# Expert 0's first item in plain float32, expert 1's weights split by VectorE

## The edit

Expert 0's first item is computed from the raw weights, one plain float32 matmul in place of three, with the gathered rows copied once (no high and low parts of the rows or of the hidden layer). Expert 0's weights are no longer split ahead. Expert 1's are split in group 0: rounded by ScalarE in batches 0 to 2, the low parts subtracted by VectorE in batches 2 and 3. GpSimd's subtractions are gone from groups 0 and 3 and from the first item. The weights of expert 2 are loaded once the first item has read expert 0's.

```diff
-            for par in range(2):
-                sp.dma_start(w1_raw[par][:], w1_v[par]).then_inc(w_in[par], 16)
+            for par in (1, 0):
+                sp.dma_start(w1_raw[par][:], w1_v[par]).then_inc(w1_in[par], 16)
...
+            sp.wait_ge(first_h_ps, FC)
+            load_w1(2, 0)
+            sp.wait_ge(y_ps, 1)
+            load_w2(2, 0)
...
             def first_item():
...
+                for f in range(FC):
+                    if f == 5:
+                        rank_group(NU - 1)
+                    if f >= 4:
+                        pe.wait_ge(first_h_act, f - 3)
                     for c in range(DC):
...
+                        m = pe.matmul(ps[:, HB[f % 4], 0:ITEM], w1_raw[0][:, c, f * P:(f + 1) * P], x_raw[:, c, :],
+                                      start=(c == 0), stop=(c == DC - 1))
+                    m.then_inc(first_h_ps, 1)
                 turn_item(2)
                 counts()
-                pe.wait_ge(lo2_done, 1)
                 for f in range(FC):
-                    if f == 6:
+                    if f == 3:
                         place_ids(NU)
...
                     for half in range(2):
-                        y = ps[:, PT + half, 0:D]
-                        h_hi_f, h_lo_f = (h[:, f, half * P:(half + 1) * P] for h in (hT_hi, hT_lo))
-                        pe.matmul(y, h_lo_f, w2_hi[0][:, f, :], start=(f == 0), stop=False)
-                        pe.matmul(y, h_hi_f, w2_lo[0][:, f, :], start=False, stop=False)
-                        m = pe.matmul(y, h_hi_f, w2_hi[0][:, f, :], start=False, stop=(f == FC - 1))
+                        m = pe.matmul(ps[:, PT + half, 0:D], h_raw[:, f, half * P:(half + 1) * P], w2_raw[0][:, f, :],
+                                      start=(f == 0), stop=(f == FC - 1))
...
@@ scalar
-                    if start and u > 0:
-                        act.wait_ge(w_in[0], 32)
-                        round_quarters(0, [2, 3] if u == 3 else [u - 1])
-                    if last and u < 3:
-                        act.wait_ge(w_in[1], 32)
-                        round_quarters(1, [[0], [1, 2], [3]][u])
-                    if last and u == 0:
...
-                        act.dma_start(w1_raw[0][:], w1_v[2]).then_inc(w_in[0], 16)
-                        act.dma_start(w2_raw[0][:], w2_v[2]).then_inc(w_in[0], 16)
+                    if start and u < 3:
+                        round_quarters(1, [[0, 1], [2], [3]][u])
@@ vector
+                    elif u >= 2:
+                        for j in ([0, 1] if u == 2 else [2, 3]):
+                            low_quarter(0, 1, j)
@@ gpsimd
-                    if isinstance(q, int) and q == 0 and u > 0:
-                        for j in ([2, 3] if u == 3 else [u - 1]):
-                            low_quarter(0, j)
-                    if last and u in (1, 2):
-                        for j in ([0] if u == 1 else [1, 2, 3]):
-                            low_quarter(1, j)
...
-            pool.tensor_tensor(xT_lo[:], x_raw, xT_hi[:].bitcast(F32), ALU.subtract).then_inc(xt_sb, 1)
...
-            for j in range(FC // 2):
-                two = slice(j * 2, j * 2 + 2)
-                pool.wait_ge(h_hi, j + 1)
-                pool.tensor_tensor(hT_lo[:, two, :], h_chunk[:, j % 2 * 2:j % 2 * 2 + 2, :],
-                                   hT_hi[:, two, :].bitcast(F32), ALU.subtract).then_inc(h_sb, 1)
```

More of the change, by code:

```diff
@@ L210, in build_xattn_moe @@
         x_raw = oT_sb[:].rearrange("p g n -> p (g n)").rearrange("p (c n) -> p c n", c=DC)
+        h_raw = pT[:].rearrange("p g j n -> p (g j n)").rearrange("p (f n) -> p f n", f=FC)
         x_in = [sem("x_of_batch_0_loaded"), sem("x_of_group_0_loaded"), sem("other_x_loaded")]
@@ L273, in build_xattn_moe @@
         early_s = sem("first_rows_listed")
-        x_raw_s = sem("first_item_copied")
         run_s = sem("totals_done")
@@ L278, in build_xattn_moe @@
         lists = sem("lists_ready")
-        w_in = [sem("ffn_weights0_loaded"), sem("ffn_weights1_loaded")]
+        w1_in = [sem("ffn_w1_0_loaded"), sem("ffn_w1_1_loaded")]
+        w2_in = [sem("ffn_w2_0_loaded"), sem("ffn_w2_1_loaded")]
+        first_h_ps = sem("first_item_hidden_in_psum")
+        first_h_act = sem("first_item_gelu_done")
         idx_s = sem("gather_indices_copied")
@@ L333, in _ @@
             sp.dma_start(x_all[:, U:, :], x_v[:, U:, :]).then_inc(x_in[2], 16)
-            for par in range(2):
-                sp.dma_start(w1_raw[par][:], w1_v[par]).then_inc(w_in[par], 16)
-                sp.dma_start(w2_raw[par][:], w2_v[par]).then_inc(w_in[par], 16)
+            for par in (1, 0):
+                sp.dma_start(w1_raw[par][:], w1_v[par]).then_inc(w1_in[par], 16)
+                sp.dma_start(w2_raw[par][:], w2_v[par]).then_inc(w2_in[par], 16)
             sp.dma_start(b2_bc[:], b2.partition_broadcast(P)).then_inc(b2_in, 16)
@@ L361, in _, with load_w1, load_w2 @@
             store_cw(NU - 1)
+            def load_w1(e, par):
+                sp.dma_start(w1_raw[par][:], w1_v[bass.ds(e, 1)].rearrange("o p c f -> (o p) c f")
+                             ).then_inc(w1_in[par], 16)
+            def load_w2(e, par):
+                sp.dma_start(w2_raw[par][:], w2_v[bass.ds(e, 1)].rearrange("o p c d -> (o p) c d")
+                             ).then_inc(w2_in[par], 16)
+            sp.wait_ge(first_h_ps, FC)
+            load_w1(2, 0)
+            sp.wait_ge(y_ps, 1)
+            load_w2(2, 0)
             sp.wait_ge(x1_out, NB * 16)
@@ L367, in _ @@
             sp.wait_ge(gat, 96)
[L369 to L373, removed]
             with sp.Fori(0, NE // 2 - 2) as pair:
                 for i in range(2):
-                    sp.wait_ge(lo1_done, pair * 2 + (i + 2))
-                    sp.wait_ge(lo2_done, pair * 2 + (i + 2))
-                    load_weights(pair * 2 + (i + 3), 1 - i)
+                    sp.wait_ge(lo1_done, pair * 2 + (i + 1))
+                    load_w1(pair * 2 + (i + 3), 1 - i)
+                    sp.wait_ge(lo2_done, pair * 2 + (i + 1))
+                    load_w2(pair * 2 + (i + 3), 1 - i)
             for i in range(2):
-                sp.wait_ge(lo1_done, NE - 2 + i)
-                sp.wait_ge(lo2_done, NE - 2 + i)
-                load_weights((NE - 1 + i) % NE, 1 - i)
+                sp.wait_ge(lo1_done, NE - 3 + i)
+                load_w1((NE - 1 + i) % NE, 1 - i)
+                sp.wait_ge(lo2_done, NE - 3 + i)
+                load_w2((NE - 1 + i) % NE, 1 - i)
             sp.wait_ge(lists, 1)
@@ L601, in _ @@
             chunks = pe.alloc_register("pe_chunks")
-            pe.reg_mov(chunks, FC)
+            pe.reg_mov(chunks, 0)
             pairs = pe.alloc_register("pe_pairs")
-            pe.reg_mov(pairs, FC // 2)
+            pe.reg_mov(pairs, 0)
             def turn_item(k):
@@ L648, in first_item @@
             def first_item():
-                def high(f):
-                    for c in range(DC):
[L652 to L668, removed]
-                    if f == 6:
[L670 to L673, removed]
+                pe.wait_ge(xt_hi, 1)
+                pe.wait_ge(w1_in[0], 16)
@@ new lines, in first_item @@
+                pe.wait_ge(w2_in[0], 16)
+                for f in range(FC):
[3 more added lines that the diff above has]
+                        pe.wait_ge(first_h_act, f - 3)
+                    for c in range(DC):
+                        m = pe.matmul(ps[:, HB[f % 4], 0:ITEM], w1_raw[0][:, c, f * P:(f + 1) * P], x_raw[:, c, :],
+                                      start=(c == 0), stop=(c == DC - 1))
+                    m.then_inc(first_h_ps, 1)
@@ L674, in first_item @@
                 turn_item(2)
                 counts()
-                pe.wait_ge(lo2_done, 1)
                 for f in range(FC):
-                    if f == 6:
+                    if f == 3:
                         place_ids(NU)
-                    if f % 2 == 0:
-                        pe.wait_ge(h_sb, f // 2 + 3)
+                    pe.wait_ge(first_h_act, f + 1)
                     for half in range(2):
-                        y = ps[:, PT + half, 0:D]
-                        h_hi_f, h_lo_f = (h[:, f, half * P:(half + 1) * P] for h in (hT_hi, hT_lo))
-                        pe.matmul(y, h_lo_f, w2_hi[0][:, f, :], start=(f == 0), stop=False)
-                        pe.matmul(y, h_hi_f, w2_lo[0][:, f, :], start=False, stop=False)
-                        m = pe.matmul(y, h_hi_f, w2_hi[0][:, f, :], start=False, stop=(f == FC - 1))
+                        m = pe.matmul(ps[:, PT + half, 0:D], h_raw[:, f, half * P:(half + 1) * P], w2_raw[0][:, f, :],
+                                      start=(f == 0), stop=(f == FC - 1))
@@ L695, in item @@
                 turn_item(k + 1)
-                pe.wait_ge(lo2_done, phase + 1)
+                pe.wait_ge(lo2_done, phase)
                 pe.wait_ge(y_s, k + 1)
@@ L715, in _ @@
             first_item()
-            pe.wait_ge(lo1_done, 2)
+            pe.wait_ge(lo1_done, 1)
```

(80 more changed lines are left out.)

## What the kernel has to compute

```
x = x + attention(layernorm(x), ctx)        # x, ctx: 16 x 128 x 256; 16 heads of 16
z = layernorm(x)                            # 2048 tokens
gate = softmax(z @ Wg + bg); top 2 of 8 experts, weights rescaled to sum 1
for e in range(8):
    h = gelu(z @ W1[e] + b1[e])             # 256 -> 1024
    y = h @ W2[e] + b2[e]                   # 1024 -> 256
    output += y * combine_w[..., e]
x = x + output
```

## The kernel as it stood

| what | value |
|---|---|
| device time of the profiled execution | 443.27 us |
| its span in the trace | 441.5 us |
| busy: TensorE / VectorE / ScalarE / GpSimd | 89% / 68% / 54% / 47% |
| 22 to 66 us (group 0): TensorE, VectorE, GpSimd busy, granted clock | 40.27, 27.36, 22.53 us of 44; 0.99 |
| 66 to 98 us (group 1) granted clock | 0.91 |
| 139 to 174 us (group 3): the same | 27.78, 30.18, 13.11 us of 35; 0.86 |
| 174 to 206.5 us (expert 0's first item, expert 1's first product): the same | 25.70, 22.24, 14.62 us of 32.5; 0.84 |
| 217 to 441 us (other items): TensorE busy, granted clock | 208.47 us of 224; 0.98 |
| value projection (two plain float32 matmuls of 256 columns, recorded as four) at 11.88 us, before the clock rose | 1.71 us |

### Its profile

How to read it: one execution, slowest core, us unless ns; L and a number is a source line. 1 busy time by engine, 2 the same in 40 slices (tenths; PEclk the granted TensorE clock), 3 DMA queues, 4 the chain that set the end, 5 groups by cost and what they waited for, 6 DMA issues and landing times.

```text
span 441.5 us, 12805 instructions
## 1 busy us (share of the span) xinstructions
PE 395.1 (89%) x4380; PEld 368.6 (83%) x4381; DVE 300.4 (68%) x821; ACT 238.5 (54%) x506; POOL 207.0 (47%) x259
## 2 busy tenths in 40 slices
PE   3899989989999966788999998999999998999990
PEld 3787779878888845678998998989999998999990
DVE  5467546777787888477656956959495866775550
ACT  3367664556666742354545745748373844744440
POOL 4255451111111362444647656666656564674553
PEclk9999997999999996599999999999999999999996
DMA  7971111111111601201873373171728132122330
GB/s 218 380 254 39 37 38 38 37 44 48 57 36 28 215 25 32 68 3 33 238 233 50 53 222 49 29 235 33 234 33 241 20 51 46 29 48 41 48 48 4
DMA packets 33031, 39.91 MB, mean 90 GB/s; under 512 B 6684, under 2 KB 29160, under 8 KB 32872
## 3 DMA queue, kind: packets, MB, share of 16 engines
q1 hardware_dynamic: 22592, 26.94, 18.4%
q0 software_dynamic: 8448, 10.16, 12.9%
q10 hardware_dynamic: 1960, 2.41, 1.7%
HBM read 31.03 MB, written 10.03 MB: 93 GB/s over the span
## 4 chain that ended last, share of the span: by engine, by line
PE 59%; DVE 16%; issue 10%; DMA 5%; POOL 4%; ACT 2%; POOLq 1%; DVEq 1%; ACTq 0%
PE ps L627 7%; PE ps L628 7%; PE ps L632 7%; PE ps L643 6%; PE ps L644 6%; PE ps L645 6%; DVE negmax L986 4%; DMA out<-yw,put_idx 3%; PE ps L475 2%; PE ps L466 2%; PE ps L442 2%; PE ps L612 2%; PE ps L448 2%; PE ps L481 2%; PE ps L457 1%
## 5 line engine op out<-in xcount | busy, mean ns | idle before, releaser
L895 ACT ACTIVATE h_chunk<-ps,bias_now 128x256 f32<-128x256 f32 x160 | 75.2, 474 | 103.9 <-PE ps L632 91.2
L627 PE MATMUL ps<-xT_hi,w_hi 128*128 128x256 f32 x320 | 82.9, 281 | 5.5 <-issue 5.3
L1520 POOL DMA_INDIRECT out<-yw,put_idx x44 | 75.2, 1709 | 23.3 <-issue 16.6
L628 PE MATMUL ps<-xT_hi,w_lo 128*128 128x256 f32 x320 | 82.1, 279 | 0.0
L643 PE MATMUL ps<-w_hi,hT_lo 128*128 128x256 f32 x280 | 80.4, 287 | 0.6 <-DVE hT_lo L1382 0.3
L644 PE MATMUL ps<-w_lo,hT_hi 128*128 128x256 f32 x280 | 78.1, 279 | 0.0
L645 PE MATMUL ps<-w_hi,hT_hi 128*128 128x256 f32 x280 | 78.0, 279 | 0.0
L627 PEld LDWEIGHTS ps<-xT_hi,w_hi 128*128 128x128 f32 x320 | 60.0, 188 | 7.1 <-issue 7.1
L632 PE MATMUL ps<-xT_lo,w_hi 128*128 128x256 f32 x320 | 63.3, 279 | 0.0
L628 PEld LDWEIGHTS ps<-xT_hi,w_lo 128*128 128x128 f32 x320 | 60.1, 188 | 0.0
L1382 DVE TENSOR_TENSOR hT_lo<-h_chunk,hT_hi 128x512 fp32r<-128x512 f32 x80 | 55.6, 695 | 2.7
(11 more groups left out here) (211 smaller groups left out, 758.1 us busy)
## 6 DMA issues: line engine op xcount, KB each, us to landing
w_raw<-in_L_ffn_W SPq DMA_DIRECT2D x16, 1024.0 KB, 8.5
ctxT<-in_ctx SPq DMA_DIRECT2D x16, 128.0 KB, 2.2
out<-x SPq DMA_DIRECT2D x16, 128.0 KB, 1.7
token_table<-xn SPq DMA_DIRECT2D x16, 128.0 KB, 1.7
w_raw<-in_L_ffn_W ACTq DMA_DIRECT2D x2, 1024.0 KB, 7.2
x_all<-in_x SPq DMA_DIRECT2D x1, 1536.0 KB, 9.2
b_bc<-in_L_ffn_b SPq DMA_DIRECT2D x1, 1024.0 KB, 14.5
out<-yw,put_idx POOLq DMA_INDIRECT x44, 4.0
```

Of the source, the lines that this page charges most:

```text
L627: pe.matmul(hidden, w_hi[:, c, :], xT_hi[:, c, :], start=(c == 0), stop=False)
L628: pe.matmul(hidden, w_lo[:, c, :], xT_hi[:, c, :], start=False, stop=False)
L895: act.activation(h_chunk[:, f % 4, :], ps[:, HB[f % 4], 0:ITEM], ACT.Gelu_apprx_tanh, bias=bias_now[par][:, f:f + 1]).then_inc(h_act, 1)
L1520: pool.indirect_dma_start(out_rows, bass.IndirectOffsetOnAxis(put_idx[:, half:half + 1], 0), yw[half][:], None, bounds_check=N - 1, oob_is ...
```

## On the chip

Faster: a run takes 3.3% less time than it did.

The changed kernel takes 429.32 us (median of 4 runs, 428.45 to 430.74) against 444.28 us (442.44 to 445.12): ratio 0.967, 95% interval 0.963 to 0.971, 15.0 us less. The forecast was 433 us, 428 to 438.5.

A forecast was written before the change was run, and what follows sets the result against it. The prediction held that TensorE does not set the time where the change acts: VectorE waits for GpSimd in group 0 and its routing bounds group 3. Gains of 6 + 3 + 2.5, about 11.5 us, gave 433 us, range 428 to 438.5.

The forecast's parts named there:

- group 3: VectorE's routing chain to the first row listing: small operations crawl while GpSimd subtracts for 7.01 us; about 6 us come off.
- group 0: VectorE waits for GpSimd: some 7 us go, 4.9 us of new subtractions return, leaving 2 us and perhaps 1 us of clock.
- the first item: Expert 0's first item: 3 us gained, as waits and slowed routing that go outweigh about 2.5 us of dearer matmuls.
- perhaps 1 us of clock: Behind group 0: perhaps 1 us gained where the stretch at the lower clock shrinks.
- VectorE's waits for the root: In group 0: a 4.36 us wait behind GpSimd's subtractions and two waits about 1.6 us too long each; some 7 us go.
- VectorE's own four subtractions: In group 0: VectorE now subtracts four quarters at 1.22 us each, 4.9 us on the engine that bounds the group.
- The price of a plain float32 matmul: In the first item: 0.43 us each, 16 taking 6.9 us against 5.8 us for 48 split ones.
- GpSimd's slowing of the routing: In the first item: GpSimd slows VectorE's routing by about 3 us, which should go.
- the lower one at the start: At the first product's start: a lower clock, half expected, would eat 2 us of the first item's 3 us gain.
- TensorE's waits for the one-hots and for the next gather: In the first item: waits of 1.8 us for the one-hots and 1.65 us for the next gather should go.
- The item loop: Behind the first item: the loop is unchanged and keeps its pace, so no gain was counted.
- The way to a slower kernel: First item all at lower clock: 27.5 us against about 11.6, group 0 gaining nothing; about 453 us, slower at chance 0.03.

## Review

### Why the prediction was right, and where its terms were wrong

The direction and the range held (433 us forecast, 428 to 438.5; measured 429.3). The sum of three terms, 6 us in group 3, 2.5 in group 0 and 3 in the first item, makes 11.5 us where 15.0 came off. It is near because errors cancelled: one term came out at nothing, one was too small, and a fourth was not seen.

- **Main cause, group 3: 6 us forecast, 6.0 us in the traces.** While GpSimd subtracted three 128 x 1024 blocks (7.01 us), three small two-input operations of VectorE's routing took 2.06 to 2.26 us each; without the subtractions the same operations take 0.15 or 0.16. That routing was the chain to the first gather, so all of it came off. With the subtractions put back into the changed kernel, results read by nobody, it took 435.0 us in place of 429.3. The cost lay in running them beside VectorE; no wait for their results was needed for it.
- **Group 0: 2 us forecast and perhaps 1 us of clock, counted as 2.5; 3.5 us in the traces, and a clock gain that wavers.** VectorE's waits for the root that GpSimd takes in each batch's layernorm fell from 2.17, 2.18 and 4.36 us to 0.6, as forecast: 6.9 us. VectorE's own four subtractions, charged at 4.9 us, take 4.7. The mis-sized term is what they cost on balance: VectorE's other idle time there shrank by 0.9 us, and a normalisation that had taken 0.81 us takes 0.41, so 3.5 us remained (6.9 + 0.9 + 0.4 - 4.7) where the sum left 2. With this part alone the kernel before fell from 443.9 to 438.7 us. In its trace TensorE stayed at full clock behind group 0 (granted 1.00 from 65 to 75 us, 0.66 before), and the lead grew by 1.9 us there. In the trace of the changed kernel 1.5 us of that are lost again at a later fall of the clock.
- **The first item: 3 us forecast, 0.5 us lost.** The price of a plain float32 matmul was right (20 recorded ones, ten matmuls, in 4.54 us at full clock). So was the price of GpSimd's slowing of the routing, about 3 us: three of VectorE's operations, two of them one-hots with one float16 input, took 1.27 to 1.33 us before and 0.23 to 0.31 after. The step that failed is the clock: the prediction half expected the lower one at the start, to cost 2 of the 3 us, and left it out of the sum. The first product took 10.1 us, up to the transposes behind it, where 6.9 were forecast at full clock and the split product before had taken 8.6, because TensorE had idled 1.8 and 3.0 us before it and began at the lower clock (granted 0.50 from 171 to 177 us). The ranks and counts that VectorE waits for stand behind these matmuls, so its routing was held up too. TensorE's waits for the one-hots and for the next gather, forecast to go, fell only from 1.78 to 0.80 and from 1.65 to 0.88 us. With TensorE kept busy before the gather, the first product took 7.3 us and the kernel 426.6 us in place of 429.3.
- **The item loop: nothing forecast, 4.4 us gained.** "The item loop behind is unchanged" was false: TensorE reads one register fewer at the head of each expert's items. Its pauses there fell from 5.3 to 1.7 us, in single ones from 1.28 to 0.59 and from 0.93 to 0.26. That line alone, in the kernel before, took 3.7 us off (440.2 against 443.9); in its trace the loop is 2.4 us shorter. The Trainium skill (DMA: Bandwidth & Descriptors, section Latency and other measured facts) gives a `tensor_load` a floor of about 600 ns. The two pauses shrank by 0.69 and 0.67 us, which fits if the register read is such a load; no run here shows that it is one. The other 2.0 us of the loop in the trace are open: the order of the weight loads had changed too, and was not tried by itself.
- **The way to a slower kernel** (a whole first item at the lower clock, 453 us) came true for a part of the first product alone: its first ten matmuls took 7.34 us, which at 0.43 us each at full clock and 0.86 at the lower makes six or seven of the 16 (an estimate from those prices). Behind them TensorE was at full clock. The 0.86 was taken from a value projection of two plain matmuls at 11.88 us in the trace before, said to stand before the clock rose; the granted clock reads 1.00 there, so the trace does not tie that row to the lower clock. Seven plain matmuls in 6.20 us (0.89 us each), beside a granted clock of 0.50, bear the price out.

The parts tested alone, 5.7 us for group 3, 5.2 for group 0 and 3.7 for the register read, make 14.6 of the 15.0 us measured, each of them uncertain by 1.6 us or more. The plain float32 product itself, the headline of the change, is what remains, about nothing; it was not run alone. What it gave was room: since expert 0's weights stay raw, expert 1's are split in group 0 and nothing is left for GpSimd to split in group 3.

### What to carry to other kernels

Work on GpSimd that nobody waits for is not free: look in the trace for two-input VectorE operations that take microseconds on a few elements (2.06 to 2.26 us here, 0.15 without), and for what GpSimd does in that moment. Read a diff's small lines in loops as well as its large blocks: one register read at the head of 8 phases was worth 3.7 us, and the whole first item lost 0.5. Where a product starts behind a gather, price it at the clock that the rows show right behind earlier idleness: here ten plain float32 matmuls took 7.34 us there and 4.54 at full clock.

### What was not expected of the hardware

- Unread matmuls can pay. Seven of them, placed before the waits of the gather, took 2.7 us off (426.6 against 429.3) although they delayed the gathered rows by 1.9 us in the traced execution. Placed behind one of these waits they took nothing off (429.1).
- The same work meets a fall of the clock in one kernel and not in another. From 85 to 95 us the granted clock was 0.86 in the changed kernel and 1.00 in the kernel with group 0 changed alone, with TensorE 8.75 and 8.74 us busy of 10. Kernels that are alike up to there differ as well: with the unread matmuls placed early, far behind this stretch, it was 1.00. What decides it is open.
- Expert 1's second gather landed 5.07 us after its issue, where it took 2.76 before. A weight load of 1 MB is issued 1.4 us ahead of it in the changed kernel, which is a likely reason, though no run took it away. TensorE waited 0.88 us for it, and 1.65 before. Chains of waits, before:

```profile
204.59 2.76 DMA rows<-token_table,get_idx
```

and after:

```profile
192.41 5.07 DMA rows<-token_table,get_idx
```
